# Row flags of a graph kernel: one row loaded and widened by TensorE and ScalarE in place of a load that repeats it over 128 partitions

**Profiler page.** One profiled execution on the slowest core, in us unless ns is written; L12 is line 12 of the kernel. 1 busy time (PEld: TensorE's weight loads), 2 busy tenths in 40 slices (PEclk: granted clock), 3 DMA queues, 4 the chain that ended last, 5 costly groups with the idle time before them and its releaser, 6 DMA issues. The chain is left out here.

```text
span 7536.3 us, 105439 instructions
## 1 busy us (share of the span) xinstructions
PE 5185.5 (69%) x20221; PEld 2970.8 (39%) x20221; DVE 4240.0 (56%) x11933; ACT 1870.1 (25%) x4446; POOL 4586.1 (61%) x4338
## 2 busy tenths in 40 slices
PE   0256555555648888866664999677399977746997
PEld 0144344344435555544441444344144433322333
DVE  1244444444435555544447666344666659988998
ACT  0122222222223333322221222233122223321111
POOL 0377777777756666656651555777155567733555
PEclk9688888888889999988886999888699989978999
DMA  7444444444446666649982455688244559944554
GB/s 311 62 99 99 98 97 96 99 98 99 99 116 185 182 178 176 173 145 295 297 270 71 148 158 163 212 275 269 76 148 157 161 191 314 315 156 124 155 162 134
DMA packets 871029, 1256.16 MB, mean 167 GB/s; under 512 B 183834, under 2 KB 422874, under 8 KB 868595
## 3 DMA queue, kind: packets, MB, share of 16 engines
q1 hardware_dynamic: 561945, 772.63, 33.2%
q0 software_dynamic: 181984, 248.06, 14.7%
q10 hardware_dynamic: 127008, 234.48, 8.2%
HBM read 742.15 MB, written 560.34 MB: 173 GB/s over the span
## 5 line engine op out<-in xcount | busy, mean ns | idle before, releaser
L1714 POOL DMA_INDIRECT src_rows_g<-x_rows,gidx_g x1176 | 1214.6, 1033 | 450.4 <-issue 340.1
L2177 POOL DMA_INDIRECT x_rows<-rows_n,sidx_n x784 | 792.6, 1011 | 873.8 <-ACT node_scores L2252 545.6
L2208 PE MATMUL p_sum_n<-scaled_n,gat_f 128*128 128x512 f32 x2352 | 1077.2, 601 | 0.0
L757 POOL DMA_INDIRECT sums_out<-rev_rows,ridx x392 | 642.6, 1639 | 227.9 <-issue 148.2
L2291 DVE TENSOR_TENSOR scaled_n<-difference_n,p_wide_n 128x512 f32<-128x512 f32 x1176 | 726.5, 678 | 38.2 <-PE p_wide_n L2193 23.0
L2208 PEld LDWEIGHTS p_sum_n<-scaled_n,gat_f 128*128 128x128 f32 x2352 | 455.8, 194 | 579.7 <-issue 573.4
L2177 POOL DMA_INDIRECT out<-normal_n,sidx_n x392 | 385.7, 984 | 472.8 <-DVE normal_n L1173 376.4
L1408 POOL DMA_INDIRECT slot_rows<-new_rows,places x392 | 396.5, 1012 | 248.6 <-DVE places L1564 116.3
L2193 PE MATMUL p_wide_n<-pieces_n,sel 12*128 12x512 bf16 x1176 | 393.3, 386 | 223.5 <-DMA pieces_n<-pieces_table 132.8
L958 DVE TENSOR_TENSOR hidden<-hid,b_edge 128x256 f32<-128x256 f32 x392 | 166.5, 425 | 668.0 <-PE hid L850 668.0
L2242 ACT ACTIVATE new_t_n<-sums_t_n,bias_cols 128x512 f32<-128x512 f32 x294 | 212.2, 722 | 1215.3 <-DVE sums_t_n L2312 1215.3
(11 more groups left out here) (320 smaller groups left out, 10086.5 us busy)
## 6 DMA issues: line engine op xcount, KB each, us to landing
alone_in_g<-x_first_t SPq DMA_DIRECT2D x294, 256.0 KB
differences<-difference_g ACTq DMA_DIRECT2D x294, 256.0 KB
difference_n<-differences SPq DMA_DIRECT2D x294, 256.0 KB
ends_t_n<-nodes_t SPq DMA_DIRECT2D x294, 256.0 KB, 3.3
x_rows<-alone_rows_g ACTq DMA_DIRECT2D x196, 272.0 KB
hidden_before_t<-hid_cols SPq DMA_DIRECT2D x98, 512.0 KB, 3.6
hidden_before<-hidden_before_t SPq DMA_DIRECT2D x98, 512.0 KB, 3.6
nodes_t<-ends_next_n ACTq DMA_DIRECT2D x196, 256.0 KB
```

The source lines that it names most:

```text
L757: pool.indirect_dma_start(sums_out[:, :], bass.IndirectOffsetOnAxis(ap=ridx[:, half, k:k + 1], axis=0), rev_rows[:, half, k, :], None, com ...
L1714: pool.indirect_dma_start(rows[:, slot, c, :], None, x_rows[:, :], bass.IndirectOffsetOnAxis(ap=gidx[:, slot, c:c + 1], axis=0)).then_inc( ...
L2177: pool.indirect_dma_start(table[:, :], bass.IndirectOffsetOnAxis(ap=sidx[:, slot, c:c + 1], axis=0), normal[:, slot, c, :] if last else ro ...
L2208: mm = nc.tensor.matmul(p_sum[place][:, :], s.gat_f[:, layer, h * D:(h + 1) * D], scaled[:, place, h, :], start=False, stop=h == HEADS - 1)
```

**Starting point.**

- time, median of 3 runs: 7551.44 us (7538.27 to 7554.63)
- the profiled execution: 7537.98 us, its span 7536.3 us
- TensorE (PE): 5185.5 us busy, 69%
- VectorE (DVE): 4240.0 us busy, 56%
- ScalarE (ACT): 1870.1 us busy, 25%
- GpSimd (POOL): 4586.1 us busy, 61%
- DMA: 1256.16 MB, mean 167 GB/s
- load of goes in the gathering stretches: 294 times 128.2 KB

**Computes.**

```python
def gat_conv(x, src, dst, W_l, a_src, a_dst, b_l):
    n = x.shape[0]
    h = (x @ W_l).reshape(n, H, -1)                 # H = 4 heads
    alpha_s = (h * a_src).sum(-1)
    alpha_d = (h * a_dst).sum(-1)
    e = jax.nn.leaky_relu(alpha_s[src] + alpha_d[dst], NEG_SLOPE)
    m = jax.ops.segment_max(e, dst, num_segments=n)
    ex = jnp.exp(e - m[dst])
    den = jax.ops.segment_sum(ex, dst, num_segments=n)
    alpha = ex / den[dst]
    msg = alpha[:, :, None] * h[src]
    out = jax.ops.segment_sum(msg, dst, num_segments=n)
    return out.mean(axis=1) + b_l
loops = jnp.arange(n, dtype=edge_index.dtype)       # an edge of each node to itself
src = jnp.concatenate([edge_index[0], loops])
dst = jnp.concatenate([edge_index[1], loops])
for i in range(3):
    y = gat_conv(x, src, dst, W[i], att_src[i], att_dst[i], bias[i])
    x = y + y @ skip_W[i] + skip_b[i]
    if i != 2:
        x = jax.nn.relu(x)
```

**Patch.** In the gathering stretches the 513 flags of a block are loaded once, as one row in one partition (goes_row), when TensorE has read the row of four blocks before. TensorE multiplies a row of ones (1 x 128) with the 512 flags, so that every partition of a PSUM bank (p_goes) holds them, and ScalarE copies the bank as bf16 into goes, from where VectorE reads them as before. Both run a block ahead of VectorE, at the head of a step. The loads behind it still wait until the scan has released its slot. The weighing stretches keep their repeating load.

```diff
--- before.py
+++ after.py
@@ -1626,7 +1626,9 @@
         gidx = sb("gidx", [P, RING, 4], I32)
         rows = sb("src_rows", [P, RING, 4, RW])
         node_rows = sb("node_rows", [P, RING, 4, RW]) if first else None
+        goes_row = sb("goes_row", [1, RING, BLOCK + 1], BF16)
         goes = sb("goes", [P, RING, BLOCK + 1], BF16)
+        p_goes = pb("p_goes", [P, BLOCK])
         ends_t = sb("ends_t", [P, 2 if first else RING, BLOCK])
         dst_t = sb("dst_t", [P, 2, BLOCK])
         difference = sb("difference", [P, 2, BLOCK])
@@ -1646,7 +1648,7 @@
             rstd = sb("rstd", [P, 2, 4])
         back_steps = 1 + MOMENT_STEPS
 
-        with phase(nc, f"gather{layer}", "gidx_fed", "gathered_a", "gathered_b", "gathered_c", "gathered_d", "src_turned",
+        with phase(nc, f"gather{layer}", "gidx_fed", "gathered_a", "gathered_b", "gathered_c", "gathered_d", "src_turned", "goes_ready", "goes_kept",
                    "node_turned", "masked", "spread", "subtracted", "scored", "node_scored", "alone_mm0", "alone_mm1",
                    "alone_mm2", "alone_act0", "alone_act1", "alone_act2", "alone_turned", "alone_copied", "nodes_a",
                    "nodes_b", "nodes_c", "nodes_d", "goes_a", "goes_b", "goes_c", "goes_d", "alone_a", "alone_b", "alone_c",
@@ -1668,11 +1670,13 @@
             def _(sp):
                 def load(j, slot):
                     if begun(j - RING):
+                        sp.wait_ge(q.goes_ready, j - RING + 1)
+                        hold(sp, q.passed)
+                    sp.dma_start(goes_row[:, slot, :], row_of(goes_table[bass.ds(BLOCK * block_at(j), BLOCK + 1)])
+                                 ).then_inc(goes_loaded[slot], 16)
+                    if begun(j - RING):
                         sp.wait_ge(q.spread, j - RING + 1)
                         hold(sp, q.passed)
-                    sp.dma_start(goes[:, slot, :], row_of(goes_table[bass.ds(BLOCK * block_at(j), BLOCK + 1)]
-                                                          ).to_broadcast([P, BLOCK + 1])
-                                 ).then_inc(goes_loaded[slot], 16)
                     if first:
                         if begun(j - RING):
                             sp.wait_ge(q.node_turned, j - RING + 1)
@@ -1718,7 +1722,18 @@
 
             @block.tensor
             def _(pe):
+                def widen_goes(n, slot):
+                    landed(pe, goes_loaded, n, slot, 1)
+                    if begun(n - 1):
+                        pe.wait_ge(q.goes_kept, n)
+                    nc.tensor.matmul(p_goes[:, :], s.ones_b[0:1, :], goes_row[:, slot, 1:BLOCK + 1], start=True, stop=True
+                                     ).then_inc(q.goes_ready, 1)
+
                 def step(j, slot):
+                    if is_block(j, 0):
+                        widen_goes(0, 0)
+                    if live(j) and live(j + 1):
+                        widen_goes(j + 1, (slot + 1) % RING)
                     if first and live(j):
                         landed(pe, nodes_loaded, j, slot, 1)
                         if begun(j - 2):
@@ -1771,7 +1786,17 @@
 
             @block.scalar
             def _(act):
+                def keep_goes(n, slot):
+                    act.wait_ge(q.goes_ready, n + 1)
+                    if begun(n - RING):
+                        act.wait_ge(q.spread, n - RING + 1)
+                    nc.scalar.copy(goes[:, slot, 1:BLOCK + 1], p_goes[:, :]).then_inc(q.goes_kept, 1)
+
                 def step(j, slot):
+                    if is_block(j, 0):
+                        keep_goes(0, 0)
+                    if live(j) and live(j + 1):
+                        keep_goes(j + 1, (slot + 1) % RING)
                     if live(j - 2):
                         n, place = j - 2, slot % 2
                         act.wait_ge(q.subtracted, n + 1)
@@ -1839,7 +1864,7 @@
                         normalise(nc, q, dve, total[:, place], normal[:, place], moments, rstd, n, place)
                     if live(j):
                         landed(dve, nodes_loaded, j, slot, 1)
-                        landed(dve, goes_loaded, j, slot, 1)
+                        dve.wait_ge(q.goes_kept, j + 1)
                         two = slot % 2
                         at = two if first else slot
                         if first:
```

**Predicted.** The prediction took DMA traffic to bound the three gathering stretches. Savings of 30, 20 and 20 us, 70 us less 8 for the added matmul and copy, gave 7,490 us, range 7,435 to 7,555 us.

**After the run.** Faster: a run takes 0.9% less time than it did.

The changed kernel took 7482.87 us (median, 7479.45 to 7492.17), the kernel before 7553.03 us beside it. The ratio is 0.991 with a 95% interval of 0.9894 to 0.9926: 0.9% faster, 70 us by the medians.

The account below looks back on a forecast made before the run.

Parts of the forecast that it names:

- What bounds the kernel here is traffic.: In the three gathering stretches, DMA traffic was said to set the pace, with engines busy 0.92, 0.82 and 0.96 of the time.
- What the load weighs: In the gathering stretches, the repeating load was counted as 128 KB a block, 7 to 9% of the bytes moved.
- The loop in the first stretch: First gathering stretch: store latency of alone_rows holds ScalarE, 5.47 us a block; less traffic saves about 0.3 us, 30 us.
- The other two stretches: Second and third gathering stretches: at most 0.4 us a block to be had; 0.2 taken for each, 20 us a stretch.
- the floor of 5.0 us a block: Second and third stretches: GpSimd's unhindered gathers, 0.95 us plus 0.30 us of issue each, were said to need 5.0 us a block.
- The new work: Added matmul of at most about 0.39 us and ScalarE copy of at most about 0.68 us a block; 8 us taken off.
- The rival: Later store of differences lengthens the block 0.3 us in two stretches, lighter traffic gives nothing: about 7,610 us; slower 0.13.
- The sum: Over the three gathering stretches, savings of 70 us, less 8 us for what the added matmul and copy cost.

**Why the prediction was right in its time and wrong about the cause.**

The forecast was 7,490 us, faster with a chance of 0.75; the kernel took 7482.87 us against 7553.03 (ratio 0.991, 0.9894 to 0.9926). The time is near, but by errors that cancel.

**The main cause.** The gain comes from no longer reading one row of HBM 128 times a block, which had slowed the first gathering stretch: it fell from 576 to 528 us, 48 of the 55 us by which the three stretches got shorter in the profiles. With the repeating load put back beside the new work, into a tile that nobody reads, the kernel was as slow as before (ratio 0.9999, 0.9986 to 1.0012). With the load replaced by one of 128 different rows, same length, same number of transfers, the kernel before took 0.9914 of its time (0.9897 to 0.993), all of the gain with the traffic still there. With one fixed row of 1,024 bytes repeated, it took 0.9987 (0.9977 to 0.9997), and its first stretch was at 571 us again. What this leaves open is the last stretch's share, told below.

**"What bounds the kernel here is traffic."** This step failed in two stretches of three, and the bytes were the wrong measure in the first. The second and third gathering stretch already ran at GpSimd's pace, or within 3% of it, that is, at the time that it needs for its four gathers of source rows a block: the kernel before had 405 us of gathers in the 523 us of the second, with 0.3 us between any two. Taking a further load of 256 KB a block away from the changed kernel brought the DMA share down to 0.81, 0.64 and 0.80 and left the stretches at 532, 522 and 532 us. Replacing one gather in four of the changed kernel by a plain load of the same size took the second stretch from 527 to 437 us. A DMA share of 0.92 to 0.96 had been read as a limit; the first stretch of that last kernel moved 341 GB/s, and that of the kernel with different rows 320, where it had been 292 before the change.

**What the load weighs.** The prediction counted it as 7 to 9% of the bytes. Cutting 128 KB off another load of the kernel before took 25 us off the first stretch, where the change took 48, so bytes do weigh there, but half as much. What the load costs beyond an ordinary one of its size is the repetition: in the first stretch 47 us between 524 us with 128 different rows and 571 with one fixed row, and 524 us is where the gathers hold the stretch, so the cost can be larger. The Trainium skill has a rule by which the odd length would have been at fault: its page DMA: Bandwidth & Descriptors, under How a descriptor splits into AXI transactions, lets a transfer that does not start on 256 bytes, or leaves a rest over them, take extra transactions. The original rows are of 1,026 bytes; by measurement, different rows of 1,026 bytes that start 1,028 bytes apart left the first stretch as short as those of 1,024 (524 and 527 us), so the odd length is not what made the original load slow.

**The loop in the first stretch.** It was named rightly: ScalarE's wait for the store of the alone rows, 232.0 us in 500 us, fell to 35.9 us. It was sized too small: 0.3 us a block, 30 us, was forecast, and from 576 to 528 us, 0.5 us a block, was measured. The stretch shortened until GpSimd's waits for VectorE (59.3 us in 500 us) were gone, and stopped there, since the next limit is GpSimd's four gathers a block. How the repeated reads lengthened the wait for that store was not looked into.

**The other two stretches.** 20 us each was forecast; the second went from 523 to 527 us and the third from 542 to 531 us. The step that failed is the floor of 5.0 us a block. It took one gather of the trace (0.95 us and 0.30 us of issue) for what a gather takes when nothing holds it up. That is the median (0.947 us), but 129 of the 1,176 gathers of the kernel before took over 1.3 us, up to 2.0. The forecast's own figure of 306.36 us for 294 gathers was 1.04 us each already. After the change the mean is 1.046 us, and where GpSimd works back to back it stays about there with far less traffic (1.06, 1.03 and 1.04 us in the three stretches with 256 KB a block less). Where it waited for VectorE in 84 of the 98 blocks it came to 0.96 us (280.26 us for 293, in the last stretch with three gathers a block). Why some gathers take longer stays open. Four times 1.046 and 0.30 us is 5.38 us a block, 528 us for 98 blocks, and the three stretches last 528, 527 and 531 us after the change. The last stretch had stood there before too: its gathers followed one another every 1.36 us before and every 1.35 us after. Of its 11 us most is that VectorE's last scan came 16 us behind the last gather before and 6 us after. One fixed row repeated left this stretch at 532 us and 128 KB less of another load at 529 us, so there the repetition is not shown to be the cause. The Trainium skill says in DMA: Bandwidth & Descriptors, section SWDGE vs HWDGE vs iDMA, that for a DMA issued from GpSimd a core of GpSimd computes the descriptors in software; the trace agrees in so far as GpSimd, working back to back, is busy 1.03 to 1.07 us for each gather, at high traffic and low.

**The new work.** The forecast took 8 us off for it. The matmul took 0.424 us in the mean (0.385 us in the median), a little over the forecast's bound of 0.39 us, and the copy 0.589 us, and the kernel with that work and the repeating load both was as fast as before. With neither, it took 0.9926 of the time before (0.9902 to 0.995), where the change took 0.991. Its three stretches sum to 14 us less than the changed kernel's, in one profile each, so a price of some us is possible, and none is shown.

**The rival** was that the store of the differences, now behind the copy, would hold up VectorE. The trace shows the store right behind the copy. With the repeating load back beside the new work, VectorE waited 155.9 us for that store in 450 us of the second stretch, where it had waited 191.4 us before, and the stretches took 568, 525 and 540 us, where they had taken 576, 523 and 542: the later store holds nothing up that shows.

**The sum** was 62 us (70 less 8 for the new work), and 70 us were measured by the medians. That they are so near is luck: 30, 20 and 20 us less 8 were forecast, 48, -3 and 11 measured, 55 us in the profiled executions (7536.3 and 7484.1 us). The rest of the difference of the medians is within the scatter of single executions.

Left open: what in the memory or the queues makes the repeated reads slow; no run looked below the DMA queue. So is why the fixed row repeated cost less than the original load in the last stretch (532 against 542 us), and what makes about one gather in nine take over 1.3 us.

**What to carry to other kernels.**

A load that repeats one row of HBM over 128 partitions can cost more than its bytes where a stretch waits for its DMA traffic, as the first one did here, and nothing where an engine sets the pace, as in the second; loading the row once and widening it with a small matmul and a copy was nearly free here, where TensorE and ScalarE had gaps. Before counting on a gain from less traffic, look whether an engine in the same stretch works back to back: here GpSimd with idle gaps of 0.3 us and nothing else, which a DMA share of 0.85 to 0.94 beside it does not rule out. Take the floor of an engine from the mean of its instruction over the stretch, not from one row of a timeline: here most gathers took 0.95 us, and the mean was 1.05 us.

**What the runs showed of the hardware.**

- Reading one row of 1 KB 128 times in a load can be slower than reading 128 rows of 1 KB: the first stretch took 571 us against 524 to 527 us, at 296 against 320 GB/s, with as many transfers, and SyncE's queue held the 16 engines 3.66 to 3.84 us a MB there against 3.49. In the last stretch it took 532 us against 527 to 528 us, and the queue's figures did not differ (2.91 and 2.94 us a MB).
- An indirect gather of 128 rows of 544 bytes keeps GpSimd, where it works back to back, for 1.03 to 1.07 us in the mean and 0.30 us more before the next, at 201 GB/s as at 308. The median is 0.94 to 0.95 us; a minority takes up to 2.0 us.
- A DMA share that reads 0.92 at 292 GB/s is not the end: the same stretch reached 1.01 and 341 GB/s without the repeating load and with one gather in four replaced by a plain load.
